# Expert stage: first combining weights spread by TensorE, eight weight sets, and the last block's routing chain in other steps

**Profiler page.** One profiled execution on the slowest core, in us unless ns is written; L12 is line 12 of the kernel. 1 busy time (PEld: TensorE's weight loads), 2 busy tenths in 40 slices (PEclk: granted clock), 3 DMA queues, 4 the chain that ended last, 5 costly groups with the idle time before them and its releaser, 6 DMA issues.

```text
span 575.4 us, 11672 instructions
## 1 busy us (share of the span) xinstructions
PE 539.7 (94%) x4143; PEld 267.2 (46%) x4143; DVE 525.7 (91%) x752; ACT 472.9 (82%) x829; POOL 155.3 (27%) x206
## 2 busy tenths in 40 slices
PE   4869999999999999999999999879798999999996
PEld 3436522222222222222222234358576888888884
DVE  7989999999999999999999977678876999999996
ACT  2540499999999999999999986848776999999995
POOL 2586104431467134422442342000000000000000
PEclk9979999999999999999999999999999999999999
DMA  6179332344234422443244160032036455454322
GB/s 209 49 191 319 79 99 51 78 113 106 64 57 113 112 72 43 111 113 87 50 92 113 58 222 19 6 119 90 22 128 209 140 155 146 138 153 146 104 78 73
DMA packets 52962, 62.25 MB, mean 108 GB/s; under 512 B 7277, under 2 KB 34685, under 8 KB 52905
## 3 DMA queue, kind: packets, MB, share of 16 engines
q1 hardware_dynamic: 50456, 58.37, 37.9%
q10 hardware_dynamic: 2448, 3.15, 1.5%
HBM read 45.46 MB, written 15.99 MB: 107 GB/s over the span
## 4 chain that ended last, share of the span: by engine, by line
PE 62%; DVE 20%; ACT 10%; issue 3%; DMA 3%; POOL 1%; SPq 1%; ACTq 0%; POOLq 0%; DVEq 0%
PE bank_o L1331 25%; PE bank_e L1313 13%; DVE g_sb L1211 12%; PE bank_m L1303 9%; ACT g_hi L917 6%; DVE g_lo L1219 6%; PE bank_e L1385 2%; PE bank_o L1340 2%; ACT oT L845 1%; DMA cb<-comb_rows 1%; PE bank_m L1494 1%; PE bank_m L1496 1%; PE bank_e L1507 1%; PE bank_m L1495 1%; PE bank_e L1504 1%
## 5 line engine op out<-in xcount | busy, mean ns | idle before, releaser
L1035 DVE TENSOR_REDUCE neg_max<-bank_m 128x1 f32<-128x1024 f32 x256 | 295.3, 1216 | 6.4 <-PE bank_m L1303 3.2
L838 ACT ACTIVATE prob<-bank_e 128x512 f32<-128x512 f32 x480 | 259.1, 596 | 34.3 <-PE bank_e L1313 28.3
L1331 PE MATMUL bank_o<-prob,Vs 128*32 128x256 f32 (+1 forms) x1968 | 158.1, 399 | 0.8
L1303 PE MATMUL bank_m<-Ks,Qs 48*128 48x512 bf16 x512 | 126.7, 383 | 5.8 <-DMA Ks<-k_rows 3.8
L1313 PE MATMUL bank_e<-Qs,Ks 50*128 50x512 bf16 x480 | 125.7, 384 | 0.3 <-ACT prob L838 0.3
L1211 DVE TENSOR_TENSOR g_sb<-g_sb,cb 128x512 f32<-128x512 f32 x128 | 83.1, 691 | 13.2 <-ACT g_sb L908 5.7
L917 ACT CAST g_hi<-g_sb 128x512 fp32r<-128x512 f32 x128 | 78.4, 623 | 20.0 <-DVE g_sb L1211 14.1
L908 ACT ACTIVATE g_sb<-bank_m,bias 128x512 f32<-128x512 f32 x128 | 85.8, 688 | 4.5 <-PE bank_m L1496 4.5
L1219 DVE TENSOR_TENSOR g_lo<-g_sb,g_hi 128x512 fp32r<-128x512 f32 x128 | 83.0, 690 | 5.8 <-ACT g_hi L917 0.7
L1331 PEld LDWEIGHTS bank_o<-prob,Vs 128*32 128x32 f32 x1968 | 40.8, 108 | 96.8 <-ACT prob L838 81.8
L1313 PEld LDWEIGHTS bank_e<-Qs,Ks 50*128 50x128 bf16 x480 | 26.9, 93 | 99.3 <-ACT prob L838 97.1
(11 more groups left out here) (171 smaller groups left out, 522.8 us busy)
## 6 DMA issues: line engine op xcount, KB each, us to landing
cb<-comb_rows SPq DMA_DIRECT2D x64, 256.0 KB, 3.4
Qs<-q_rows SPq DMA_DIRECT2D x32, 192.0 KB, 4.1
Ks<-k_rows SPq DMA_DIRECT2D x31, 192.0 KB, 4.4
raw_w<-in_w SPq DMA_DIRECT2D x32, 128.0 KB, 2.6
high_rows<-high_w SPq DMA_DIRECT2D x16, 256.0 KB, 2.1
low_rows<-low_w SPq DMA_DIRECT2D x16, 256.0 KB, 2.6
w_hi<-high_rows SPq DMA_DIRECT2D x16, 256.0 KB, 2.7
w_lo<-low_rows SPq DMA_DIRECT2D x16, 256.0 KB, 3.0
```

Of the source, the lines that this page charges most:

```text
L838: act.activation(prob[:, at:at + wide, :], bank_e[:, bank * TB:(bank + wide) * TB].rearrange("p (a t) -> p a t", t=TB), ACT.Exp, scale=flo ...
L1035: dve.tensor_reduce(neg_max[q][:, r:r + 1], bank_m[r % 2][:, :], AX.X, ALU.max, negate=True).then_inc(max_ok, 1)
L1303: mm = pe.matmul(bank_m[r % 2][:, half * TB:(half + 1) * TB], Qs[q][rows, hh, t * P:(t + 1) * P], Ks[q][rows, hh, :], start=True, stop=True)
L1331: mm = pe.matmul(bank_o[hh * VW:(hh + 1) * VW, cols], Vs[p][:, half * (KT // 2) + at, hh, :], prob[:, (phase * UNITS + u) % RING, cols], s ...
```

**Starting point.**

| what | before |
|---|---|
| time, median of 3 runs | 579.39 us (578.31 to 579.53) |
| profiled execution: its own time, its span | 577.17 us, 575.4 us |
| TensorE busy, share of the span | 539.7 us, 94% |
| VectorE busy, share | 525.7 us, 91% |
| ScalarE busy, share | 472.9 us, 82% |
| mean granted TensorE clock | 0.994 of full speed |
| VectorE, multiplying by combining weights (L1211) | 128 x 691 ns, idle before 13.2 us |
| ScalarE, high parts (L917) | 128 x 623 ns, idle before 20.0 us |

**Reference program.**

```python
x = x + ga * attention(layernorm(x) * (1 + ca) + sa)
h = layernorm(x) * (1 + cb) + sb
probs = softmax(h @ router_w + router_b)
topw, topi = top_k(probs, 4)
topw = topw / sum(topw)
combine = sum(one_hot(topi, 16) * topw[..., None], axis=2)
for e in range(16):                       # every expert on every token
    hmid = gelu(h @ w1[e] + b1[e])
    acc += (hmid @ w2[e] + b2[e]) * combine[:, e:e+1]
x = x + gb * acc
```

**Change tried.** There are eight sets of expert weights instead of four, so the stage's first part has 32 steps (experts 0 to 7 on blocks 0 to 2, then on block 3) and the second part the other 32. Sets 4 to 7 are loaded after steps 5, 7, 9 and 11; the later ones with the first eight steps of the second part. The combining weights of steps 0 and 1 are made by matmuls of a broadcast column of `comb` with the identity, into two banks of PSUM that VectorE reads; from step 2 on they come through DRAM as before. The second biases and the combining weights are cut by GpSimd into a high and a low fp32r part, and each block's bias is two fp32r matmuls (high and low biases together with the high weights; high biases with the low weights), in steps 8 to 11 of the second part. The pieces of block 3's chain are put into other steps, its division, transposes and ScalarE copies among them; the exponentials of its router stay on ScalarE, now after step 9. Block 3's weights are turned after step 14. Declarations of tiles and semaphores are left out of the diff.

```diff
@@ -60,7 +60,7 @@
                24: ((4, 0),), 26: ((4, 1),), 28: ((5, 0),), 30: ((5, 1),)}
 SUMS_AT = 8
 OUT_AFTER = 7
-WS = 4
+WS = 8
@@ -227,6 +236,8 @@
         bank_y = [bank_s[0], bank_s[1], bank_o[:, :], bank_x]
         bank_t = [bank_m[1][:, 0:TB], bank_x]
+        bank_c = [bank_s[1], bank_x]
...
@@ -340,6 +356,12 @@
         N_MODIN, N_PROJ, N_V, N_CONST, N_LATE = 2, 2, 2, 4, 2
         N_ZEROED = NBUF
+        LAST_COMB = 14
+        BY_PE = 2
+        SETS_AT = (5, 7, 9, 11)
@@ -443,17 +465,29 @@
             sp.dma_start(w_lo[p][:, :, :].rearrange("p w i -> p (w i)").bitcast(F32),
                          low_rows[bass.ds(e, 1), :, :].rearrange("e p i -> (e p) i")).then_inc(w_in[p], 16)
-        def store_comb(sp, t, low, count):
+        def store_comb(eng, rows, turned, t, low, count, stored):
             tiles = slice(t, t + count)
-            sp.dma_start(comb_rows.rearrange("e (t q) -> t e q", q=P)[tiles, :, :],
-                         combT[low:low + count * E, t // KT, :]).then_inc(comb_out, 16)
+            eng.dma_start(rows.rearrange("e (t q) -> t e q", q=P)[tiles, :, :],
+                          turned[low:low + count * E, t // KT, :]).then_inc(stored, 16)
+        def store_comb_parts(sp, t, low, count):
+            store_comb(sp, comb_hi_rows, combT_hi.bitcast(F32), t, low, count, parts_out)
+            store_comb(sp, comb_lo_rows, combT_lo.bitcast(F32), t, low, count, parts_out)
+        def bring_comb_parts(sp, cols):
+            for r in (slice(0, E), slice(E, 2 * E)):
+                sp.dma_start(comb_hi[r, cols].bitcast(F32), comb_hi_rows[:, cols]).then_inc(comb_back, 16)
+            sp.dma_start(comb_lo[:, cols].bitcast(F32), comb_lo_rows[:, cols]).then_inc(comb_back, 16)
         def bring_comb(sp, e, s, k, n):
-            wait(sp, gc_ok, (s - NCB + 1) * ICH)
+            if s >= NCB + BY_PE:
+                sp.wait_ge(gc_ok, (s - NCB + 1) * ICH)
             sp.dma_start(cb[k % NCB][:, :], comb_rows[bass.ds(e, 1), n * TB:(n + 1) * TB].rearrange("e t -> (e t)")
                          .partition_broadcast(P)).then_inc(cb_in[k % NCB], 16)
@@ -577,31 +611,44 @@
             store_cut(sp, NSTEP - 1)
             sp.wait_ge(combT_ok, 1)
-            store_comb(sp, 0, 0, KT)
-            store_comb(sp, KT, 0, BT)
+            store_comb(sp, comb_rows, combT, KT, 0, BT, comb_out)
+            store_comb(sp, comb_rows, combT, 0, 0, KT, comb_out)
             sp.wait_ge(comb_out, 32)
             for k, (p, n) in enumerate(BEGINNING):
-                if k == NCB:
+                if k < BY_PE:
+                    continue
+                if k == 10:
+                    sp.wait_ge(b2_cut, 2)
+                    sp.dma_start(b2_parts[E:2 * E, :].bitcast(F32), b2_low[:, :].bitcast(F32)).then_inc(b2_in, 16)
+                    sp.wait_ge(comb_cut, 2)
+                    store_comb_parts(sp, 0, 0, KT)
+                    store_comb_parts(sp, KT, 0, BT)
+                if k == 13:
                     sp.wait_ge(o_tr, NSTEP)
-                    sp.dma_start(comb_e[:, 0:(NBLK - 1) * TB], comb_rows[:, 0:(NBLK - 1) * TB]).then_inc(comb_back, 16)
+                    sp.wait_ge(parts_out, 64)
+                    bring_comb_parts(sp, slice(0, (NBLK - 1) * TB))
+                if k == LAST_COMB + 3:
+                    sp.wait_ge(combT_ok, 2)
+                    store_comb(sp, comb_rows, combT, KT + BT, BT * E, BT, comb_out)
+                if k == LAST_COMB + 5:
+                    sp.wait_ge(comb_cut, 4)
+                    store_comb_parts(sp, KT + BT, BT * E, BT)
                 if k == BEGINNING.index((0, NBLK - 1)):
-                    sp.wait_ge(combT_ok, 2)
-                    store_comb(sp, KT + BT, BT * E, BT)
                     sp.wait_ge(comb_out, 48)
                 bring_comb(sp, p, k, k, n)
-            sp.dma_start(comb_e[:, (NBLK - 1) * TB:], comb_rows[:, (NBLK - 1) * TB:]).then_inc(comb_back, 16)
+                if k in SETS_AT:
+                    sp.wait_ge(score_mm, NSTEP * UNITS)
+                    q = 4 + SETS_AT.index(k)
+                    load_weights(sp, q, q, 0)
+            sp.wait_ge(parts_out, 96)
+            bring_comb_parts(sp, slice((NBLK - 1) * TB, NBLK * TB))
             sp.wait_ge(cut_out, E * 32)
-            for p in range(WS - 1):
-                load_weights(sp, WS + p, p, BEGINNING.index((p, NBLK - 1)) + 1)
-            with sp.Fori(1, E // WS - 1) as i:
-                for k, (p, n) in enumerate(REGULAR):
-                    bring_comb(sp, i * WS + p, i * WS * NBLK + k, k, n)
-                    if n == NBLK - 1:
-                        load_weights(sp, i * WS + (p + WS - 1), (p + WS - 1) % WS, i * WS * NBLK + p * NBLK)
             for k, (p, n) in enumerate(REGULAR):
-                bring_comb(sp, E - WS + p, (E - WS) * NBLK + k, k, n)
-                if k == NBLK - 1:
-                    load_weights(sp, E - 1, WS - 1, (E - WS) * NBLK)
+                bring_comb(sp, WS + p, WS * NBLK + k, k, n)
+                if k < WS:
+                    load_weights(sp, WS + k, k, BEGINNING.index((k, NBLK - 1)) + 1)
             o_t = out.rearrange("b (n p) c -> p (b n) c", p=P)
             for n in range(NBLK):
@@ -735,19 +782,35 @@
             pool.wait_ge(in_late, 16 * N_LATE)
             for p in range(WS):
                 place_bias(pool, p, p, 0)
-
-
-            for n in range(NBLK):
+            pool.tensor_tensor(b2_parts[0:E, :], b2_sb[:, :], ones_w[0:E, 0:1].broadcast_to([E, C]), ALU.mult).then_inc(b2_cut, 1)
+            pool.wait_ge(b2_cut, 1)
+            pool.tensor_tensor(b2_low[:, :], b2_sb[:, :], b2_parts[0:E, :].bitcast(F32), ALU.subtract).then_inc(b2_cut, 1)
+            def inverse_deviation(n):
                 pool.wait_ge(eps2, n + 1)
                 r = slice(n * BT, (n + 1) * BT)
                 pool.tensor_tensor(rstd[:, r], veps[:, r], neg_half[:, r], ALU.pow).then_inc(rstd2, 1)
-
+            def cut_comb(gi, rows, columns):
+                count = rows.stop - rows.start
+                pool.wait_ge(combT_ok, gi + 1)
+                pool.tensor_tensor(combT_hi[rows, columns, :], combT[rows, columns, :],
+                                   ones_w[rows, 0:1].unsqueeze(2).broadcast_to([count, columns.stop - columns.start, P]),
+                                   ALU.mult).then_inc(comb_cut, 1)
+                pool.wait_ge(comb_cut, 2 * gi + 1)
+                pool.tensor_tensor(combT_lo[rows, columns, :], combT[rows, columns, :],
+                                   combT_hi[rows, columns, :].bitcast(F32), ALU.subtract).then_inc(comb_cut, 1)
+            for n in range(NBLK):
+                inverse_deviation(n)
+            cut_comb(0, slice(0, P), slice(0, B))
+            cut_comb(1, slice(P // 2, P), slice(1, 2))
             for p in range(WS):
                 place_bias(pool, WS + p, p, (BEGINNING.index((p, NBLK - 1)) + 1) * ICH)
-            with pool.Fori(2, E // WS) as i:
-                for p in range(WS):
-                    place_bias(pool, i * WS + p, p, (i * WS + p - (WS - 1)) * NBLK * ICH)
         @block.scalar
@@ -919,20 +982,22 @@
             act.wait_ge(in_late, 16 * N_LATE)
             for k, (p, n) in enumerate(BEGINNING):
                 gelus(p, k, k, p, n)
+                if k == 2:
+                    out_projection(NBLK - 1)
+                if k == 6:
+                    modulate_h2(NBLK - 1)
+                if k == 9:
+                    high_half(NBLK - 1)
+                high_parts(k, k)
+                if k == 9:
+                    route_exp(1)
                 if k == 0:
                     act.wait_ge(pv_mm, NSTEP * KT)
                     act.copy(oT[:, :], bank_o[:, :]).then_inc(oT_ok, 1)
-                    out_projection(NBLK - 1)
-                if k == 4:
-                    modulate_h2(NBLK - 1)
-                if k == 5:
-                    high_half(NBLK - 1)
-                high_parts(k, k)
-                if k == 6:
-                    route_exp(1)
-                if k == 9:
+                if k == LAST_COMB:
                     act.wait_ge(comb_tr, 2)
                     act.wait_ge(comb_out, 32)
+                    act.wait_ge(comb_cut, 2)
                     act.copy(combT[:, 1, :], bank_t[1][:, P:2 * P]).then_inc(combT_ok, 1)
             for i in range(1, E // WS):
                 for k, (p, n) in enumerate(REGULAR):
@@ -1089,9 +1154,9 @@
                 dve.wait_ge(mv2, (n + 1) * BT)
                 dve.tensor_scalar(veps[:, r], mv[:, r, 1], EPS, None, ALU.add).then_inc(eps2, 1)
-            def normalise2(n):
+            def normalise2(n, tiles=range(BT)):
                 dve.wait_ge(rstd2, n + 1)
-                for t in range(n * BT, (n + 1) * BT):
+                for t in (n * BT + t for t in tiles):
                     dve.tensor_scalar(xn[:, t, :], x1[:, t, :], mv[:, t, 0:1], rstd[:, t:t + 1],
                                       ALU.subtract, ALU.mult).then_inc(xn2, 1)
```

(104 more changed lines are left out.)

**Outcome.** Run time went down by 0.5%.

The kernel after takes 574.79 us (median of 20 runs, 573.55 to 577.70) against 577.66 us of the kernel before, run beside it: a ratio of 0.995, 95% interval 0.9933 to 0.9968. That is 1.8 to 3.9 us saved, 2.9 us by the medians. The forecast was 7.6 us saved from 579.4 us, so 571.8 us with a range of 568.4 to 575.8; the time lies in the upper part of that range, and the saving is under half of the forecast. Of the 20 runs, 15 took 573.55 to 574.89 us and five took 577.21 to 577.70 us, these five at a mean granted clock of 0.985 to 0.988 and the others at 0.989 to 0.994.

What follows compares the result with a forecast made beforehand. TensorE's back-to-back matmuls were taken to bound the last 47 gaps, leaving a late start and 16.1 us of excess. 5.1 + 16.1 - 13.6 = 7.6 us saved; 579.4 - 7.6 = 571.8 us, range 568.4 to 575.8.

Steps and rivals of the forecast that it cites:

- The start: Before step 0: weights spread by TensorE let weighing begin near 373.2 us and not 378.3, 5.1 us gained.
- The wait at step 16: One 4.1 us wait for combining weights, queued behind weight loads that wait for sums; eight weight sets should end it.
- The chain in the steps: Last block's chain between the steps: its 6.3 us stay, moved division adds 0.6, moved copies, turns and spreads 2.0.
- excess: First 16 gaps take 59.4 us, 16.1 more than 16 x 2.71 = 43.3; 13.6 us forecast after the change.
- The biases: Bias matmuls, about 2.7 us of gelu waits before, become eight matmuls at 0.23 us, 1.8 us in all.
- The strongest rival: Sync queue: three gates each delay combining weights by 4.1 us, 12.3 us lost, 584.1 us; chance of slower 0.05.

**Why the prediction was wrong: what the start gave, the steps and the biases took back.**

The measured saving is 2.9 us (1.8 to 3.9); 7.6 us were forecast. From the end of the attention to the last weighing, the two profiles differ by 194.13 - 190.62 = 3.5 us, which is the sum to explain. **Main cause:** the change does take away 12.1 us of waiting: 5.3 us ahead of step 0, a 4.1 us wait for combining weights at step 16, and 2.7 us in which the float32 bias matmuls held up gelu. But it gives back 8.6 us: 5.1 us in the first 16 steps, where the last block's chain now meets the pipeline, and 3.55 us in steps 40 to 43, where the bias matmuls now stand with TensorE as the limit. The forecast had 2.6 us and 1.8 us for these two.

That the time lay in the forecast's range all the same was luck with the reference: the forecast counted from 579.4 us, and the kernel before took 577.66 us beside the new one. Counted from 579.4, the 2.9 us saved would have given 576.5 us, outside 568.4 to 575.8.

1. **The start: right.** Forecast was that spreading the first two steps' weights by TensorE lets VectorE begin 5.1 us sooner. It began 2.10 us after the last exponentials and not 7.44: 5.34 us. With the spread alone taken out of the kernel after, step 0 slid by 5.07 us and the kernel took 580.8 us, a ratio of 1.0033 to before.

2. **The wait at step 16: right that it ends.** Forecast was that eight sets of weights end the 4.1 us wait, and they do. But eight sets are not needed for it. With four sets and only the queue's order changed, so that combining weights are asked for between the weight loads, the kernel took 575.28 us, 0.9944 of before (0.9918 to 0.997), which cannot be told from the 0.995 of the whole change. There the wait's net worth in the stretch was 2.3 us: 1.3 us of it had covered the last block's bias matmuls, and in the kernel before VectorE ran for eight steps behind the wait at about 2.64 us and not 2.72, which returned 0.6 us.

3. **The chain in the steps: the step that failed.** Forecast was that the 6.3 us of the last block's chain work stay, and that the pieces moved into the steps (division, ScalarE copies, turns, spreads) add 0.6 + 2.0 = 2.6 us. They added 5.1 us. With the 2.95 us for which gelu waits while ScalarE switches its table for the exponentials, which stayed, the forecast was 11.8 us of excess up to step 16; it was 57.70 - 43.3 = 14.4 us, 2.6 us more. The error was to price the pieces by their lengths. In the kernel before, the division and the turning of the last sums and attention rows ran between the turned weights (ready at 372.0 us) and the first weighing (378.32 us), and the output product began just behind; that wait was not idle time. These are the division and, on TensorE, the turned rows and the output product:

```profile
376.37 0.26 DVE L1048 RECIPROCAL rden<-bank_o 128x16 f32<-128x16 f32 x1 [2.25 <-PE bank_o L1340]
...
377.10 0.63 PE L1346 MATMUL bank_e<-id_f,attn 128*128 128x128 f32 x4 [0.77 <-DVE attn L1050]
378.50 0.68 PE L1354 MATMUL bank_e<-wo_g,attnT 128*128 128x128 f32 x4 [0.77 <-ACT attnT L873]
```

   Spread through a pipeline with double buffers, the pieces make their neighbours wait. In the profile after, VectorE waits 1.2 us for the second spread, 0.5 us for the turned sums, 2.2 us in two steps for high parts and 1.2 us in two steps for gelu. The dearest was one position: TensorE stood still for 2.2 us ahead of the transposes of the normalised rows. With those and ScalarE's step on them one step later, and the router's matmuls likewise, the gaps from step 6 to 8 fell from 7.35 to 5.53 us, and the stretch from 190.62 to 188.88 us.

   Two kernels without the spread show the dealing alone. With the pieces dealt out the kernel took 580.8 us, with them in their old places (eight sets and cut biases in both) 576.69 us, 0.9961 of before: dealing costs 4.1 us, and steps 0 to 16 are 5.8 us longer, of which 1.6 us is one fall of TensorE's clock (it is also at 0.50 from 380 to 385 us, behind a stand-still of 4.5 us, which the other kernel does not have). The kernel after, with spread and dealing, starts step 0 4.9 us sooner than that second one and takes 4.2 us more for steps 0 to 16. So spread and dealing were worth 1.2 us together in the stretch, and 0.6 us by the ratios, not the 2.5 us (5.1 - 2.6) of the forecast. The spread with the pieces in their old places was not run.

4. **The biases: a term that was mis-sized.** Forecast was eight fp32r matmuls at 0.23 us, 1.8 us. They cost 3.55 us: left out, all four gaps are 2.72 us for 3.6. With operands of 128 rows in their place the gaps are 3.17 us, so 1.8 us are the matmuls, and 1.75 us come with operands of 32 and 16 rows among those of 128. The Trainium skill, TensorEngine Tiling (Array Packing), Key Properties, says that changing the tiling mode drains TensorE; if that is what happens here, it costs 0.44 us for a pair (3.61 - 3.17). The rows fit in that starts are 0.32 to 0.34 us apart there and 0.23 elsewhere; that it is a drain, no run here shows. The float32 form before cost 2.7 us where it could be seen (a gap of 5.40 us, 2.64 with the biases moved away) and 1.3 us more under the wait at step 16, so cutting and moving the biases brought about 0.5 us, not the 0.9 us (2.7 - 1.8) of the forecast.

5. **The strongest rival: did not happen.** Gates in the sync queue could have delayed combining weights three times by 4.1 us (584.1 us). No wait of VectorE for the combining weights' DMA is in the profile after.

In sum: 7.6 forecast, 0.2 more from the start, 2.6 less from the chain, 1.75 less from the biases is 3.5 us. The medians show 2.9 us, and 3.5 lies within their interval. The two profiled runs themselves are only 2.3 us apart, because the attention ended 1.18 us later in the one after, in code that the change leaves alone; what makes that part differ from execution to execution stays open.

**What to carry to other kernels.**

Before a wait is counted as a gain, list what other engines do inside it: work that hid in the wait comes back as soon as the wait is gone, and in a pipeline with double buffers a piece costs the waits of its neighbours and not its length. Ask of each piece dealt out whether its input is ready when the in-order engine reaches it; one position here was worth 1.7 us. Where two parts of a change act on the same wait, as the spread and the dealing did, build each without the other. Matmuls added to a loop that TensorE bounds are to be priced with their operands' rows. For a late load, look at the order of its queue first: a few lines there were worth as much as the whole change, within the intervals.

**What the runs showed of the hardware.**

**Operands of few rows among those of 128 cost extra.** Two fp32r matmuls of 512 columns with 32 and 16 rows between others of 128 rows lengthen a step by 0.89 us; two of 128 rows by 0.45 us.

**After a stand-still of about 2.1 us TensorE's clock fell in two profiles and not in two others.** The kernel after, that with bias operands of 128 rows, that without the bias matmuls and that without the spread all have an idle of 2.1 to 2.2 us ahead of the same transposes. The first two kept their clock. In the kernel without the bias matmuls the windows view shows (length, busy time of TensorE, its loads, VectorE, ScalarE and GpSimd, then the granted clock, DMA share, GB/s):

```profile
396.00:398.00 2.00, 0.15 (x1) 0.15 (x2) 2.00 (x5) 1.72 (x3) 0.00 (x0) 1.00 0.47 73
398.00:399.00 1.00, 1.00 (x6) 0.90 (x6) 1.00 (x2) 0.27 (x1) 0.00 (x0) 0.59 0.83 150
399.00:400.00 1.00, 1.00 (x4) 0.80 (x3) 0.00 (x0) 1.00 (x3) 0.00 (x0) 0.50 1.02 385
400.00:401.00 1.00, 1.00 (x3) 0.76 (x3) 0.96 (x2) 0.53 (x2) 0.00 (x0) 0.50 0.74 242
```

A granted clock of 0.5 is the lower of the two levels, 1.2 GHz for 2.4. The step there took 5.29 us for 3.71, so 1.6 us were lost. In the kernel without the spread the same step took 5.28 us; with the transposes one step later TensorE had no such idle and the clock stayed at 1.00. The Trainium skill, TensorE: Matmul & The Clock Gate, What's actually happening, describes a gate with these two rates that goes by how busy the engine has been; the rows agree in the two levels and in the idle ahead of the fall. Why equal idles end differently, no run here shows.

**Such falls also come outside the changed code.** The profile without the bias matmuls has another one, at 0.50 from 358 to 360 us, while the attention ends. From VectorE's last turning of shifts to the end of the attention that profile takes 33.13 us (339.80 to 372.93) and the one of the kernel after 31.60 us (340.46 to 372.06). So 1.5 us were lost ahead of steps 40 to 43, where alone the two kernels differ.
